# A fixed-point selective-scan block: layer-norm and squaring work moved from VectorE to ScalarE, the chain's places moved, and the chunk loop written out

## The chip, the cores and the metric

One core of a Trainium2 chip runs the whole kernel. The metric is the device time in microseconds of one execution. The kernel before takes 2224.51 us (median of 3 runs, 2222.97 to 2225.69); the profiled execution took 2224.48 us.

## The reference

The block is an adaptive layer norm, a selective-scan ("Mamba"-like) attention branch solved as a fixed point, and a mixture-of-experts branch behind it. Only the fixed point matters here. With 2 sequences of 1024 tokens and 256 inner channels, each of nine evaluations does:

```python
def fp_step(y_prev):
    x_tilde = (x - y_prev) @ W_mix.T + y_prev
    bc = _shift1(y_prev) @ W_bc.T
    Bt = bc_normalize(B0 + bc[..., :D_STATE])      # v / max(|v|, eps)
    Ct = bc_normalize(C0 + bc[..., D_STATE:])
    y = _selective_scan(x_tilde, delta, A, Bt, Ct, D)   # h = exp(dt*A)*h + dt*u*b ; y = h.c + D*u
    return layer_norm(y)
y_star = fori_loop(0, 8, lambda i, y: y + 0.99 * (fp_step(y) - y), 0)
y = fp_step(y_star)
```

All arrays are float32. The state h has 256 x 16 = 4096 rows, that is 32 tiles of 128 partitions.

## The kernel before

The 1024 tokens are worked in 4 chunks of 256 tokens (NC = 4). In each chunk the 9 evaluations of the two sequences b = 0, 1 make 18 **slots** (UC = 18), alternating between the sequences, so that while sequence b is scanned, the chain between two evaluations of the other sequence is worked. 4 chunks of 18 slots are 72 slots. Slot 0 and slot 17 of a chunk are written out; the 16 slots between them are a hardware loop of 8 turns (`Fori(0, EV - 1)`) of two slots each. Around that, the first three chunks are themselves turns of a hardware loop, `Fori(0, NC - 1)`, and the fourth is a second copy of the code.

What the engines do in one slot:

- **VectorE (DVE)** runs 32 scans of 128x256 (L885), tiles 0 to 31. Between them it issues the steps of the chain; each step is put behind one tile by a table of places (D_STATS, D_AGGR, ... at the top of the file: 7, 8, 9, 12, 14, 14, 14, 18, 18, 22).
- **GpSimd (POOL)** multiplies each group of 4 scanned tiles by C (L382) and keeps the last column (L385). The ring `hring` has 4 slots of 4 tiles.
- **TensorE (PE)** transposes the inputs `U` of two tiles into a bank of `ups` (L1308, a ring of 4 banks), starts y with the skip term D*u (L1280), sums the products over the states (L1287), and in the chain transposes y back (L1320, `back_y`), transposes the normalised y forth (L1329, `forth_n`), and does the products with W_bc (L1246) and W_mix (L1239, L1251).
- **ScalarE (ACT)** forms U = v*B (L469, 32 instructions a slot), evicts y (L524), takes roots (L531, L480), and forms Bn, cexp and crep of the next slot.

The chain from one evaluation of a sequence to its next, with the semaphore that each step waits for: `yTs` (ACT) - `back_y` (PE) - `stats`, `aggregate` (DVE) - `sd` = root of the variance (ACT, L531, waits l_agg) - `normalise` (DVE L841 reciprocal, L844 two subtract-and-multiply, waits l_sd) - `forth_n` (PE, waits l_n) - `update` (DVE L852, waits n_T) - `mix_y` (PE, waits y_new) - `bc_copy` (DVE L785, waits bc_mm) - `bc_square` (L792) - `bc_sum` (L796) - ssf, sdb (ACT L478, L480, waits bc_ok) - `inverse` (DVE L808) and `v_mixed` (L813) - Bn, cexp (ACT) - `rep_c` (PE) - crep (ACT). Every engine works its instructions strictly in the order in which they are written.

Between two chunks stands a stretch without scans: softplus for the next chunk (DVE, L932 to L939), the last layer norm, the gating with z, the output product, and the decays (ACT L511) from the banks that PE transposes (L1391). The first slot of a chunk then waits for those.

Of the kernel before, what the change touches and what calls it, by code (L numbers as in the profile page):

```python
# [66 lines left out]
def adaln_block_kernel(nc, hidden, WinT, WxT, Wdt9, AlogS, WbcT, WzyT, WmixT, chanT, WoutT,  # L67
                       Ws1, bs1T, Ws2, bs2, We1, be1T, We2, be2, Wr, br, cT, wmod, consts, out):
    ctx = ExitStack()
    with ctx:  # L70
# [290 lines left out]
        def _(pool):  # L361
# [25 lines left out]
            with pool.Fori(0, NC) as c:  # L387
# [66 lines left out]
        def _(act):  # L454
# [59 lines left out]

            def slot(u, b, i, nth=None, last=False, nxt=True, ahead=None):
# [14 lines left out]
                act.wait_ge(l_agg, w * 2 + 2)  # L530
                A(sd[:, 0:NT], mv[:, 0:NT, 1], ACT.Sqrt, bias=EPS).then_inc(l_sd, 1)  # L531
# [74 lines left out]
            def chunk(c, more):  # L606
# [148 lines left out]
        def _(dve):  # L755
# [229 lines left out]
            def chunk(c, more):  # L985
# [715 lines left out]
```

## Time and profile before

The page of the profiled execution (2224.48 us; its span from the first to the last instruction is 2222.7 us):

| engine | busy us | share of the span | instructions |
|---|---|---|---|
| PE (matmul) | 1686.8 | 76% | 13914 |
| DVE | 2033.2 | 91% | 3917 |
| ACT | 1471.3 | 66% | 3758 |
| POOL | 1593.5 | 72% | 1293 |

The granted TensorE clock was 0.967 of full speed in the mean. The chain that ended last is put down to issue 32%, PE 22%, POOL 19%, DVE 18%, ACT 4%. The costliest groups are POOL L382 (1362.5 us busy), DVE L885, the scans (1519.9 us), and ACT L469 (895.4 us). DVE is the engine that is nearly always busy. Its longest waits over the whole span lie outside the steady slots. A busy time counts overlapped instructions once, so two that follow each other closely cost less than twice their mean.

### The profile page before, as it was taken

What the parts mean: (1) busy time and instruction counts of PE and PEld (TensorE: products, weight loads), DVE (VectorE), ACT (ScalarE), POOL (GpSimd) and SP (SyncE); (2) the same over time, 40 slices, a digit from 0 to 9 for tenths busy, and PEclk for the clock granted to TensorE, in tenths of its full rate; (3) what the DMA queues carried; (4) which work ended last, traced back from release to release, by engine and by line L of the source; (5) the groups of instructions that cost most, each with busy time, mean ns of one, the idle gap of its engine ahead of it and who ended that gap; (6) DMA issues with size and microseconds to landing.
All of it is one profiled execution on the core that took longest, in us unless ns stands there. A gap on an engine that the chain in (4) does not pass through costs nothing.

```text
span 2222.7 us, 47439 instructions
## 1 busy us (share of the span) xinstructions
PE 1686.8 (76%) x13914; PEld 1210.5 (54%) x13914; DVE 2033.2 (91%) x3917; ACT 1471.3 (66%) x3758; POOL 1593.5 (72%) x1293
## 2 busy tenths in 40 slices
PE   3777777777777777777777777777777777776985
PEld 2555555554555555555555555555555555544774
DVE  4899999998799999998899999999899999996465
ACT  3877767766776767766777677766776777663354
POOL 0788777875688778874687778875777887782574
PEclk7999999998999999998999999999999999997998
DMA  5000000000000000000000000000000000005013
GB/s 49 1 1 0 0 0 0 0 0 1 2 1 0 0 0 0 0 0 2 1 1 0 0 0 0 0 0 1 1 0 0 0 0 0 0 0 161 23 50 90
DMA packets 58463, 21.39 MB, mean 10 GB/s; under 512 B 38934, under 2 KB 54956, under 8 KB 58380
## 3 DMA queue, kind: packets, MB, share of 16 engines
q1 hardware_dynamic: 55628, 14.74, 3.0%
q0 software_dynamic: 2752, 5.64, 1.0%
q8 instruction: 40, 0.66, 0.1%
q14 instruction: 43, 0.35, 0.1%
HBM read 15.46 MB, written 4.92 MB: 9 GB/s over the span
## 4 chain that ended last, share of the span: by engine, by line
issue 32%; PE 22%; POOL 19%; DVE 18%; ACT 4%; SPq 2%; DVEq 1%; DMA 1%; POOLq 1%; ACTq 0%
POOL gring L382 15%; DVE hring L885 9%; PE ups L1308 7%; PE yps L1287 5%; DVE xD L817 2%; PE mm L1320 2%; PE yps L1280 2%; DVE U L936 2%; SPq L299 2%; ACT decay L511 2%; POOL hcar L385 1%; ACT yTs L524 1%; POOL y_rows L430 1%; PE ups L1623 1%; POOL U L423 1%
## 5 line engine op out<-in xcount | busy, mean ns | idle before, releaser
L382 POOL TENSOR_TENSOR gring<-hring,crep 128x1024 f32<-128x1024 f32 x576 | 1362.5, 2365 | 413.9 <-DVE hring L885 350.1
L885 DVE TENSOR_TENSOR_SCAN hring<-decay,hcar,ups 128x256 f32<-128x256 f32 x2304 | 1519.9, 726 | 28.9 <-PE ups L1308 19.8
L469 ACT ACTIVATE U<-v,Bn 128x256 f32<-128x256 f32 x2176 | 895.4, 496 | 0.0
L1308 PE MATMUL ups<-ident,U 128*128 128x128 f32 x4608 | 645.9, 281 | 7.7 <-issue 6.5
L1308 PEld LDWEIGHTS ups<-ident,U 128*128 128x128 f32 x4608 | 508.8, 142 | 209.9 <-issue 186.1
L1287 PE MATMUL yps<-gring,sel 128*32 128x256 f32 x4608 | 371.7, 393 | 318.3 <-POOL gring L382 318.3
L1287 PEld LDWEIGHTS yps<-gring,sel 128*32 128x32 f32 x4608 | 91.6, 108 | 462.1 <-POOL gring L382 401.0
L483 ACT ACTIVATE Bn<-bcs,rn 128x16 f32<-128x16 f32 x144 | 36.4, 300 | 148.9 <-DVE rn L808 148.9
L1251 PE MATMUL mm<-imix,yT 128*128 128x256 f32 x544 | 134.2, 390 | 0.0
L492 ACT ACTIVATE crep<-mm 128x512 f32<-128x512 f32 x144 | 78.2, 595 | 69.1 <-PE mm L1267 69.1
L524 ACT ACTIVATE yTs<-yps 128x256 f32<-128x256 f32 x136 | 51.0, 375 | 104.5 <-PE yps L1287 104.5
L194 POOL TENSOR_TENSOR U<-v,Bn 128x1024 f32<-128x1024 f32 x16 | 39.4, 2490 | 108.2 <-DVE v L813 108.2
L385 POOL COPY hcar<-hring 128x4 f32 (+1 forms) x576 | 110.6, 192 | 0.0
L1251 PEld LDWEIGHTS mm<-imix,yT 128*128 128x128 f32 x544 | 98.2, 191 | 10.5
L486 ACT ACTIVATE cexp<-bcs,rn 128x512 f32<-128x512 f32 x144 | 94.9, 706 | 0.0
L1267 PE MATMUL mm<-ident,cexp 128*128 128x128 f32 x576 | 75.7, 275 | 18.4 <-ACT cexp L486 18.4
L478 ACT ACTIVATE ssf<-ss 128x4 f32<-128x4 f32 x72 | 14.8, 206 | 98.1 <-DVE ss L796 98.1
L1329 PE MATMUL mm<-ident,nrm 128*128 128x128 f32 x288 | 47.0, 286 | 42.6 <-DVE nrm L844 42.6
L1280 PE MATMUL yps<-ident,xD 128*128 128x128 f32 x576 | 78.6, 281 | 0.0
L1320 PE MATMUL mm<-ident,yTs 128*128 128x128 f32 x288 | 49.0, 295 | 36.5 <-ACT yTs L524 34.4
L1267 PEld LDWEIGHTS mm<-ident,cexp 128*128 128x128 f32 x576 | 65.6, 143 | 20.0 <-issue 15.6
L511 ACT ACTIVATE decay<-mm,Aneg 128x512 f32<-128x512 f32 x96 | 57.1, 717 | 26.6 <-PE mm L1391 26.4
(234 smaller groups left out, 1988.7 us busy)
## 6 DMA issues: line engine op xcount, KB each, us to landing
decay<-in_We SPq DMA_DIRECT2D x12, 384.0 KB, 7.1
decay<-in_We SPq DMA_DIRECT2D x12, 192.0 KB, 7.0
gring<-y_rows SPq DMA_DIRECT2D x8, 256.0 KB, 4.9
xmid<-in_hidden SPq DMA_DIRECT2D x8, 128.0 KB, 3.2
h_rows<-U SPq DMA_DIRECT2D x4, 256.0 KB, 2.3
out<-xmid SPq DMA_DIRECT2D x8, 128.0 KB, 1.9
U<-h_rows,nx POOLq DMA_INDIRECT x43, 2.8
y_rows<-U,nx POOLq DMA_INDIRECT x43, 2.3
```

The costliest lines, as they stand in the source:

```text
L382: nc.gpsimd.tensor_tensor(gring[:, g % 4, :, :], hring[:, g % 4, :, :], crep[:, b, q:q + 1, :].to_broadcast([128, 4, T]), ALU.mult).then_i ...
L385: nc.gpsimd.tensor_copy(car, hring[:, g % 4, :, T - 1]).then_inc(carried, 1)
L469: last = A(U[:, q, tt, :, 32 * n:32 * n + 32], v[:, b, tt, :].rearrange("p (k d) -> p k d", k=8), ACT.Copy, scale=Bn[:, b, tt, 4 * q + n:4 ...
L486: A(cexp[:, tt, :, :], bcs[:, tt, 1, :].rearrange("p (n o) -> p n o", o=1).to_broadcast([128, NS, 32]), ACT.Copy, scale=rn[:, tt, 1:2]).th ...
L511: last = A(decay[:, tile, :, :].rearrange("p b t -> p (b t)"), src, ACT.Exp, scale=Aneg[:, tile:tile + 1])
L885: last = V.tensor_tensor_scan(hring[:, g % 4, j, :], decay[:, tile, b, :], ups[:, (2 * g + k) % 4, (j % 2) * T:(j % 2 + 1) * T], car(tile, ...
L1251: last = MM(mm[:, 0, tt * DI:(tt + 1) * DI], yT[:, b, k, 1 + 128 * tt:129 + 128 * tt], imix[:, k, :], start=False, stop=(k == 1), skip_gro ...
L1267: last = TR(mm[:, q // 2, (q % 2) * T + 128 * tt:(q % 2) * T + 128 * tt + 128], cexp[:, tt, 4 * q:4 * q + 4, :].rearrange("p n d -> p (n d ...
L1280: MM(yps[:, blk, 128 * tt:128 * tt + 128], xD[:, b, tt, 128 * blk:128 * blk + 128], ident[:, :], start=(tt == 0), stop=False, skip_group_c ...
L1287: last = MM(yps[32 * j:32 * j + 32, g % 2, 0:T], sel[:, :], gring[:, g % 4, j, :], start=False, stop=(g // 2 == 3), skip_group_check=True)
L1308: last = TR(ups[:, (2 * g + k) % 4, (j % 2) * T + 128 * tt:(j % 2) * T + 128 * tt + 128], U[:, q, tt, 4 * blk + j, :], ident[:, :])
L1320: last = TR(mm[:, 0, tt * DI + 128 * blk:tt * DI + 128 * blk + 128], yTs[:, blk, 128 * tt:128 * tt + 128], ident[:, :])
```

## The change

Five things are changed, and the order of the rest stays.

1. ScalarE normalises y: `normalise` on DVE keeps only the reciprocal; ScalarE computes -mean, then -mean*rs for each of the two token tiles, and then Identity(rs*y + (-mean*rs)) from PSUM, twice.
2. ScalarE squares bc: `bc_square` goes from DVE to the head of `c_tiles` on ScalarE.
3. Later places: D_UPDATE 12 to 13, D_COPY 14 to 16, D_SUM 14 to 17, D_INVERSE and D_INPUTS 18 to 20, D_DX 22 to 23; on PE `forth_n` goes behind the reduction of its group, (3, 1) to (3, 2).
4. The four skip-term products of each block (L1280) are issued with is_transpose.
5. The loop over the chunks is written out for DVE, ACT, PE and POOL: the same code four times in a row, the inner loop of 8 turns still a loop in each.

In the diff below the first two hunks are the tables of places, the next three are ScalarE (`root` and `normalise` stand in every slot and for the last y of a chunk), then follow VectorE's `normalise`, TensorE's skip term and the loop as VectorE has it; ScalarE and TensorE have it alike, and GpSimd had `Fori(0, NC)`.

```diff
-P_BACK, P_FORTH, P_MIX, P_REP = ((1, 2), (3, 1), (4, 1), (7, 0))
+P_BACK, P_FORTH, P_MIX, P_REP = ((1, 2), (3, 2), (4, 1), (7, 0))
-D_STATS, D_AGGR, D_NORM, D_UPDATE, D_COPY, D_SQUARE, D_SUM, D_INVERSE, D_INPUTS, D_DX = \
-    (7, 8, 9, 12, 14, 14, 14, 18, 18, 22)
+D_STATS, D_AGGR, D_NORM, D_UPDATE, D_COPY, D_SUM, D_INVERSE, D_INPUTS, D_DX = \
+    (7, 8, 9, 13, 16, 17, 20, 20, 23)
...
             def c_tiles(vu, b):
+                act.wait_ge(m_step, vu + 1)
+                A(sq[:, :, :, :], bcs[:, :, :, :], ACT.Square).then_inc(sq_ok, 1)
                 act.wait_ge(bc_ok, vu + 1)
...
+            def root(w):
+                act.wait_ge(l_agg, w * 2 + 2)
+                A(sd[:, 0:NT], mv[:, 0:NT, 1], ACT.Sqrt, bias=EPS).then_inc(l_sd, 1)
+                A(negm[:, :], mv[:, 0:NT, 0], ACT.Copy, scale=-1.0).then_inc(l_neg, 1)
+            def normalise(w):
+                act.wait_ge(l_neg, w + 1)
+                act.wait_ge(l_rs, w + 1)
+                for tt in range(NT):
+                    A(nmr[:, tt:tt + 1], negm[:, tt:tt + 1], ACT.Copy, scale=rs[:, tt:tt + 1]).then_inc(l_nmr, 1)
+                for tt in range(NT):
+                    act.wait_ge(l_nmr, w * NT + tt + 1)
+                    A(nrm[:, tt, :], mm[:, 0, tt * DI:(tt + 1) * DI], ACT.Identity, bias=nmr[:, tt:tt + 1],
+                      scale=rs[:, tt:tt + 1]).then_inc(l_n, 1)
...
-                act.wait_ge(l_agg, w * 2 + 2)
-                A(sd[:, 0:NT], mv[:, 0:NT, 1], ACT.Sqrt, bias=EPS).then_inc(l_sd, 1)
+                root(w)
+                normalise(w)
...
             def normalise(w):
                 dve.wait_ge(l_sd, w + 1)
                 V.reciprocal(rs[:, 0:NT], sd[:, 0:NT]).then_inc(l_rs, 1)
-                dve.wait_ge(l_rs, w + 1)
-                for tt in range(NT):
-                    V.tensor_scalar(nrm[:, tt, :], mm[:, 0, tt * DI:(tt + 1) * DI], mv[:, tt, 0:1], rs[:, tt:tt + 1],
-                                    ALU.subtract, ALU.mult).then_inc(l_n, 1)
...
                        MM(yps[:, blk, 128 * tt:128 * tt + 128], xD[:, b, tt, 128 * blk:128 * blk + 128], ident[:, :],
-                           start=(tt == 0), stop=False, skip_group_check=True)
+                           start=(tt == 0), stop=False, is_transpose=True, skip_group_check=True)
...
-            with dve.Fori(0, NC - 1) as c:
-                chunk(c, True)
-            chunk(NC - 1, False)
+            for c in range(NC):
+                chunk(c, c < NC - 1)
```

On VectorE, in the first slot of the inner loop, from the step behind tile 9 to the update, these rows stood in a row before (`nrm` is the normalised y, `yT` its update, a SCALAR_TENSOR_TENSOR with `hring` is one scan):

```order
L841 RECIPROCAL rs<-sd 128x2 [waits l_sd]
L844 TENSOR_SCALAR nrm<-mm,mv,rs 128x256 [waits l_rs]
L844 TENSOR_SCALAR nrm<-mm,mv,rs 128x256
L880 REGISTER_ALU
L885 ISA [waits u_ok]
L885 SCALAR_TENSOR_TENSOR hring<-decay,hcar,ups 128x256
L885 ISA
L885 SCALAR_TENSOR_TENSOR hring<-decay,hcar,ups 128x256
L880 REGISTER_ALU
L885 ISA [waits carried,u_ok]
L885 SCALAR_TENSOR_TENSOR hring<-decay,hcar,ups 128x256
L852 SCALAR_TENSOR_TENSOR yT<-mm,damp,gy 128x256 [waits gy_ok,n_T]
```

and stand there now, from the same step:

```order
L856 RECIPROCAL rs<-sd 128x2 [waits l_sd]
L891 REGISTER_ALU
L896 ISA [waits u_ok]
L896 SCALAR_TENSOR_TENSOR hring<-decay,hcar,ups 128x256
L896 ISA
L896 SCALAR_TENSOR_TENSOR hring<-decay,hcar,ups 128x256
L891 REGISTER_ALU
L896 ISA [waits carried,u_ok]
L896 SCALAR_TENSOR_TENSOR hring<-decay,hcar,ups 128x256
L896 ISA
L896 SCALAR_TENSOR_TENSOR hring<-decay,hcar,ups 128x256
L863 SCALAR_TENSOR_TENSOR yT<-mm,damp,gy 128x256 [waits gy_ok,n_T]
```

The two `nrm` instructions are gone, and a fourth scan stands ahead of `yT`.

A little later on the same engine, from the copy of bc to its sum of squares, before (`bcs` is bc, `sq` its square, `ss` the sum):

```order
L785 TENSOR_TENSOR bcs<-mm,xm 128x64 [waits bc_mm]
L791 ISA
L792 TENSOR_TENSOR sq<-bcs 128x64 [waits m_step]
L795 REGISTER_ALU
L796 TENSOR_REDUCE ss<-sq 128x4 [waits m_step]
```

and now:

```order
L805 TENSOR_TENSOR bcs<-mm,xm 128x64 [waits bc_mm]
L896 ISA
L896 SCALAR_TENSOR_TENSOR hring<-decay,hcar,ups 128x256
L811 REGISTER_ALU
L812 TENSOR_REDUCE ss<-sq 128x4 [waits sq_ok]
```

The square is gone, and a scan stands between the copy and the sum, which now waits for ScalarE (sq_ok).

On ScalarE, in the same slot, from the root to the floor of the sum of squares, before (`sd` is the root, `U` the product v*B, `ssf` the floored sum):

```order
L530 ISA
L531 ACTIVATE sd<-mv 128x2 [waits l_agg]
L469 ACTIVATE U<-v,Bn 128x8x32 x4
L469 ACTIVATE U<-v,Bn 128x8x32 [waits u_ok]
L469 ACTIVATE U<-v,Bn 128x8x32 x7
L477 REGISTER_ALU
L478 ACTIVATE ssf<-ss 128x4 [waits bc_ok]
```

and now:

```order
L522 ACTIVATE sd<-mv 128x2 [waits l_agg]
L523 ACTIVATE negm<-mv 128x2
L530 ACTIVATE nmr<-negm,rs 128x1 [waits l_rs,l_neg]
L530 ACTIVATE nmr<-negm,rs 128x1
L532 REGISTER_ALU
L533 ACTIVATE nrm<-mm,nmr,rs 128x256 [waits l_nmr] x2
L471 ACTIVATE U<-v,Bn 128x8x32 x4
L471 ACTIVATE U<-v,Bn 128x8x32 [waits u_ok]
L471 ACTIVATE U<-v,Bn 128x8x32 x7
L479 REGISTER_ALU
L480 ACTIVATE sq<-bcs 128x64 [waits m_step]
L482 ACTIVATE ssf<-ss 128x4 [waits bc_ok]
```

ScalarE waits there for the reciprocal (l_rs) between the root and the next twelve `U`, and the square `sq` (waits m_step) stands behind them.

## Rows read from the trace of the kernel before

**Rows 1.** one steady slot; per engine busy us (instructions), then clock, DMA, GB/s
```profile
916.68:941.83 25.15, 19.57 (x172) 13.75 (x172) 25.02 (x48) 17.82 (x49) 19.97 (x17) 1.00 0.00 0
```

**Rows 2.** timeline of DVE, the same slot; start us, us, engine, line, operation
```profile
923.86 0.14 DVE L841 RECIPROCAL rs<-sd 128x2 f32<-128x2 f32 x1
...
924.95 2.01 DVE L885 TENSOR_TENSOR_SCAN hring<-decay,hcar,ups 128x256 f32<-128x256 f32 x3
926.88 0.85 DVE L852 SCALAR_TENSOR_TENSOR yT<-mm,damp,gy 128x256 f32<-128x256 f32 x2
927.65 1.37 DVE L885 TENSOR_TENSOR_SCAN hring<-decay,hcar,ups 128x256 f32<-128x256 f32 x2
929.05 0.23 DVE L785 TENSOR_TENSOR bcs<-mm,xm 128x64 f32<-128x64 f32 x1
929.31 0.23 DVE L792 TENSOR_TENSOR sq<-bcs 128x64 f32<-128x64 f32 x1
929.57 0.22 DVE L796 TENSOR_REDUCE ss<-sq 128x4 f32<-128x64 f32 x1
929.71 2.65 DVE L885 TENSOR_TENSOR_SCAN hring<-decay,hcar,ups 128x256 f32<-128x256 f32 x4
932.28 0.15 DVE L808 RECIPROCAL rn<-sdb 128x4 f32<-128x4 f32 x1
932.35 0.66 DVE L813 TENSOR_TENSOR v<-mm,delta 128x512 f32<-128x512 f32 x1
```

**Rows 3.** timeline of ACT, the same slot; the bracket is the wait before
```profile
923.35 0.20 ACT L531 ACTIVATE sd<-mv 128x2 f32<-128x2 f32 x1 [1.31 <-DVE mv L837]
923.46 4.88 ACT L469 ACTIVATE U<-v,Bn 128x256 f32<-128x256 f32 x12
929.83 0.21 ACT L478 ACTIVATE ssf<-ss 128x4 f32<-128x4 f32 x1 [1.48 <-DVE ss L796]
...
932.47 0.51 ACT L483 ACTIVATE Bn<-bcs,rn 128x16 f32<-128x16 f32 x2 [2.20 <-DVE rn L808]
```

**Rows 4.** timeline of PE, the same slot
```profile
921.86 1.06 PE L1280 MATMUL yps<-ident,xD 128*128 128x128 f32 x8
...
925.09 0.66 PE L1329 MATMUL mm<-ident,nrm 128*128 128x128 f32 x4 [0.58 <-DVE nrm L844]
...
928.04 0.98 PE L1246 MATMUL mm<-wbc,yT 128*128 128x32 f32 x8
...
931.32 1.09 PE L1308 MATMUL ups<-ident,U 128*128 128x128 f32 x8
```

**Rows 5.** groups of ACT: one shape, count, busy us and mean ns
```profile
L571 ACT ACTIVATE yT<-mm,chan 128x256 f32<-128x256 f32 x16 | 8.2, 561 | 17.6 <-PE mm L1329 17.6
```

**Rows 6.** timeline of DVE around the three chunk ends
```profile
552.40 0.69 DVE L965 TENSOR_TENSOR xmid<-yps,xmid 128x512 f32 x1 [0.86 <-PE yps L1505]
...
576.72 0.23 DVE L785 TENSOR_TENSOR bcs<-mm,xm 128x64 f32<-128x64 f32 x1 [5.14 <-PE mm L1246]
...
1051.04 0.69 DVE L965 TENSOR_TENSOR xmid<-yps,xmid 128x512 f32 x1 [0.86 <-PE yps L1505]
...
1074.77 0.23 DVE L785 TENSOR_TENSOR bcs<-mm,xm 128x64 f32<-128x64 f32 x1 [5.14 <-PE mm L1246]
...
1549.17 0.69 DVE L965 TENSOR_TENSOR xmid<-yps,xmid 128x512 f32 x1 [0.86 <-PE yps L1505]
...
1565.53 0.23 DVE L785 TENSOR_TENSOR bcs<-mm,xm 128x64 f32<-128x64 f32 x1 [5.14 <-PE mm L1246]
```

**Rows 7.** timeline of PE behind the first chunk's end
```profile
555.59 1.96 PE L1308 MATMUL ups<-ident,U 128*128 128x128 f32 x8 [3.34 <-issue]
```

**Rows 8.** timeline of PE, slot 17 of the first chunk
```profile
508.08 0.64 PE L1287 MATMUL yps<-gring,sel 128*32 128x256 f32 x8
```

**Rows 9.** timeline of DVE and ACT, the last norm of the first chunk
```profile
533.31 0.22 DVE L796 TENSOR_REDUCE ss<-sq 128x4 f32<-128x64 f32 x1
...
534.83 0.19 ACT L478 ACTIVATE ssf<-ss 128x4 f32<-128x4 f32 x1
```

More of the change, by code:

```diff
@@ L137, in adaln_block_kernel @@
         rs = sb("rs", [128, NTT])
+        negm = sb("negm", [128, NT])
+        nmr = sb("nmr", [128, NT])
         nrm = sb("nrm", [128, NT, DI])
@@ L385, in multiply @@
                     nc.gpsimd.tensor_copy(car, hring[:, g % 4, :, T - 1]).then_inc(carried, 1)
-            with pool.Fori(0, NC) as c:
+            for c in range(NC):
                 pool.wait_ge(bn_ok, c * UC + 1)
@@ L638, in chunk @@
                     xm_out(c + 1)
-                act.wait_ge(l_agg, (w + 1) * 2 + 2)
-                A(sd[:, 0:NT], mv[:, 0:NT, 1], ACT.Sqrt, bias=EPS).then_inc(l_sd, 1)
+                root(w + 1)
+                normalise(w + 1)
                 y_final(w + 1, 1)
@@ L664, in _ @@
             decay_start(0)
-            with act.Fori(0, NC - 1) as c:
-                chunk(c, True)
-            chunk(NC - 1, False)
+            for c in range(NC):
+                chunk(c, c < NC - 1)
             for c in range(NC):
@@ L787, in bc_copy @@
                                 xm[:, b * NT:(b + 1) * NT, DI:XW], ALU.add).then_inc(m_step, 1)
-            def bc_square(vu):
-                dve.wait_ge(m_step, vu * 2 + 1)
-                V.tensor_tensor(sq[:, :, :, :], bcs[:, :, :, :], bcs[:, :, :, :], ALU.mult).then_inc(m_step, 1)
             def bc_sum(vu):
-                dve.wait_ge(m_step, vu * 2 + 2)
+                dve.wait_ge(sq_ok, vu + 1)
                 V.tensor_reduce(ss[:, :, :], sq[:, :, :, :], AX.X, ALU.add).then_inc(bc_ok, 1)
@@ L861, in mixed @@
             def mixed(vu, b, nth):
-                return [(D_COPY, lambda: bc_copy(vu, b, nth)), (D_SQUARE, lambda: bc_square(vu)),
+                return [(D_COPY, lambda: bc_copy(vu, b, nth)),
                         (D_SUM, lambda: bc_sum(vu)),
@@ L995, in chunk @@
                 if more:
-                    ln1_stats(c + 1, False)
+                    ln1_stats(c + 1, True)
                 after = chain(w, 0, last=True)
                 if more:
-                    after = [(1, lambda: ln1_norm(c + 1, False)), (5, lambda: ln1_mod(c + 1))] + after
+                    after = [(1, lambda: ln1_norm(c + 1, True)), (5, lambda: ln1_mod(c + 1))] + after
                 scans(w + 1, 1, EV - 1, True, after=after)
@@ L1032, in chunk @@
                                     None, ALU.mult).then_inc(o_sc, 1)
-                residual(c, not more)
+                residual(c, True)
             ln1_stats(0, True)
@@ L1057, in _ @@
             dve.wait_ge(x_in, 16 * N_X)
-            with dve.Fori(0, NC - 1) as c:
-                chunk(c, True)
-            chunk(NC - 1, False)
+            for c in range(NC):
+                chunk(c, c < NC - 1)
             f_stats(NC - 1)
@@ L1519, in _ @@
                 delta_bank(0, k)
-            with pe.Fori(0, NC - 1) as c:
-                chunk(c, True)
-            chunk(NC - 1, False)
+            for c in range(NC):
+                chunk(c, c < NC - 1)
             def f_tokens(c):
```

5 lines of the change are left out of this document (2 added, 3 removed).

## The prediction

> **What bounds the kernel now.** I read the busy table first (DVE 91%, no other engine above 76%), then one steady slot as a window: in 25.15 us DVE is busy 25.02, PE 19.57, ACT 17.82, POOL 19.97, at full clock [rows 1]. So in the steady slots DVE is the bound, and an instruction taken from it is worth what it occupies there, as long as what it waited for still comes in time. There are 8 turns x 2 slots x 4 chunks = 64 steady slots. Then the timelines of DVE, ACT and PE over that slot [rows 2 to 4], to see what each step costs from its start to the start of the next, and how much slack each hand-over has; and last the ends of the chunks [rows 6, 7, 9], where DVE waits and the rest sets the time. All times below "at x" are us from the slot's start, 916.68 [rows 1]. A scan takes (932.28 - 929.71) / 4 = 0.64 [rows 2].
>
> **The steady slot, DVE.** Taken away: (a) the two normalising instructions. From the reciprocal to the next scan are 924.95 - 923.86 = 1.09; a reciprocal with nothing waiting for it costs 932.35 - 932.28 = 0.07 [rows 2], so 1.02. (b) The square, 929.57 - 929.31 = 0.26. (c) The copy of bc costs 0.26 (929.31 - 929.05) because the square waits for it; followed by a scan it should cost like the sum, 929.71 - 929.57 = 0.14, so 0.12. (d) A small wait: the two scans from 927.65 should end their turn at 928.93, the copy starts at 929.05 when PE's bc product ends (928.04 + 0.98 = 929.02) [rows 2, 4]; with the copy two places later this 0.12 goes. Together 1.52: a slot of 23.63 if nothing new waits.
>
> **The steady slot, what is late next.** ACT takes over, and works in order. The reciprocal still ends at 7.32 (923.86 + 0.14 - 916.68). ACT has the root done at 6.87 [rows 3]. The two nmr are tiny with a pointer scale, like Bn: a pair 0.51, so the second ends at about 7.86 [rows 3]. The two Identity from PSUM are the form of L571: 561 ns each, and 8.2 busy for 16, so a pair 1.02 [rows 5]. The first starts at about 7.77, the second ends at 8.79. Before, DVE's pair ended at about 8.35, since PE took it up at 925.09 [rows 4]. So nrm is 0.44 later. PE's four transposes last 0.66 [rows 4], n_T is there at about 9.5. DVE reaches the update at 7.25 + 4 x 0.64 = 9.81 (place 13): 0.3 of slack, no wait. Update 0.77 (927.65 - 926.88), three scans: the copy at 12.50. PE's bc product ended at 12.34 before; it follows the third quarter of U, which ACT now ends at 8.69 + 1.70 = 10.39 instead of 8.5 (4 of the 12 U of [rows 3]); PE's inputs of tiles 16 to 19 stood at 10.43 before, so they don't move. Fine, with 0.15 of slack.
>
> Then comes the one wait I expect. The twelve U take 4.88 [rows 3] and stand ahead of the square. They start at 8.69 now (6.78 before), so the square starts at 13.57 and ends at about 13.79 (an immediate-operand ACT instruction of this size is 0.20 to 0.21, [rows 3]). DVE is at the sum at 12.50 + 0.14 + 0.64 = 13.28. It waits 0.53. The bounds: 0 (U or norm overlap better, or the copy is what waits) and 1.0 (another 0.4 or so on the nmr and norm pieces, which have no row with both operands of one column). I take 0.53, as it comes from the nearest rows. Behind it: PE's inputs for tiles 20 to 23 stood at 14.64 [rows 4]; tile 20 now starts at 15.24, and the first bank of two tiles, half of the 1.09, is done at about 15.2. Nearly touching, which means that were the square earlier, PE would take 0.3 of the gain back. rn at place 20 comes at 15.9, sdb at about 14.6. ACT's other waits in the slot are 1.31 for mv, 1.48 for ss, 2.20 for rn [rows 3]; its new work is 0.11 + 0.41 + 0.92 + 0.2, about 1.6, on 17.82 of a slot of 24: it has room. POOL's 19.97 fits too [rows 1]. Slot: 23.63 + 0.53 = 24.16, a gain of 0.99. **64 x 0.99 = 63.4.**
>
> **Skip term as transposes.** Eight of them take the place of eight products of the same 128x128 shape; PE is idle for some 5 us of a slot [rows 1]. I cost it 0; the ends are -0.5 and +0.5 us a slot on PE, off the path either way, since PE's reductions wait for POOL.
>
> **First slot of a chunk.** There DVE waits 5.14 for PE's bc product at the copy [rows 6], and nothing of the change brings that product earlier or later. Two scans (1.28) now stand ahead of the copy and fall into the wait, and (b) and (c) give 0.38: 1.66 each, **4 x 1.66 = 6.6**.
>
> **The chunk loop written out.** From the residual to that copy: 576.72 - 552.40 = 24.32 at the first chunk end, 1074.77 - 1051.04 = 23.73 at the second, but 1565.53 - 1549.17 = 16.36 at the third [rows 6]. The same work, but the third runs straight into the second copy of the code, while at the first two the engines jump back to the head of the loop; PE then stands 3.34 with nothing to wait for ("issue") ahead of its first transposes [rows 7], and the rest of the excess follows from that start: PE, ACT's decays and the banks take turns. Written out, all three should be like the third: 7.96 + 7.37 = **15.3**. Bounds: 0, if the new code has to be loaded as slowly, and 17. The Trainium skill ("Runtime: NRT & Kernel Launch", Instruction fetch mechanics) says that instructions are prefetched in sequence only and that a taken branch out of the window stalls; by this rule the trace agrees, with 3.34 us on PE at a jump back.
>
> **What is lost at the chunk ends.** (1) Behind the last norm, DVE squared and summed bc of the next chunk at once (ss at 533.31). Now the square stands on ACT behind y_final: ssf stood at 534.83 directly behind that [rows 9]; the norm's 0.44 on top, and 0.2 for the square: the sum can start at about 535.5. DVE stands still for 2.2, and softplus, decays and all behind it are on the path. (2) In slot 17, PE's `forth_n` now stands behind a reduction of 0.64 [rows 8]; y_final, and with it the chain to the next softplus, comes up to 0.6 later, while DVE's saving there is eaten by waits for PE. 3 x (2.2 + 0.6) = **8.4 lost**. In the last chunk slot 17 gains 1.02 and its last norm loses 0.4: 0.6 gained.
>
> **Sum.** 63.4 + 6.6 + 15.3 + 0.6 - 8.4 = 77.5 us. The profiled execution took 2224.48, which is the median of the runs (2224.51) to 0.03: 2147.0 us.
>
> **Rivals.**
> - *No new wait* (0.2): the square comes in time, the slot is 23.63 to 23.8. Another 0.35 to 0.53 x 64 = 22 to 34: 2113 to 2125. For it: a single ACT instruction less would do. Against: the twelve U in front.
> - *ACT is later than I think* (0.17): nmr and norm pieces cost 0.3 to 0.6 more in all, the update waits for n_T and the sum for the square; the slot gains only 0.4 to 0.7. 2165 to 2185.
> - *Writing out brings nothing* (0.08): the pause of 3.34 is there at each piece of new code. Against: the third chunk end shows none. 2147 + 15 = 2162.
> - *Other side, ACT closes a ring* (0.04): ACT waits in turn for PE, DVE, PE and POOL; if its waits don't shrink as DVE quickens, the 1.6 of new work lengthens the slot itself. It decides once ACT's work (17.82 + 1.6 = 19.4) plus what it must wait exceeds 25.15, thus from 5.7 of waits that can't be hidden; it waits 7.3 in all now. A slot of 25.7 would give 64 x 0.55 - 14 = 21 slower: 2246. Against: four of its five waits are for steps tied to DVE's scans, which come earlier.
> - *The transposes are cheaper than the products* (0.05): at most all but a quarter of the skip term's 1.06 goes [rows 4], PE is 0.8 earlier behind it, and only where PE leads, in the first slots, does it count: 4 x 0.8 = 3 less, 2144. Against: PE's existing transposes of that shape take 1.09 for eight, as long as the eight products [rows 4]. The Trainium skill ("TensorE: Matmul & The Clock Gate", Terms) calls the transpose mode 4x faster for FP32; the rows don't bear this out for transposes of 128 columns.
>
> **The numbers.** The likeliest case is 2147 us, chance 0.46 for 2130 to 2160. The range, 2118 to 2170, takes in most of *no new wait* and the nearer part of *ACT later*, and leaves out about 0.2. About 0.2% (4.5 us) is what a measurement can tell from no change: faster 0.95, same 0.01, slower 0.04.
>
> **What would show each step.** A steady slot of 24.2 us with DVE's only wait ahead of the sum (ss <- ACT sq, about 0.5) and none ahead of yT or bcs; ACT's square directly behind twelve U; three chunk ends of about 15.6 to 16.4 from residual to the first copy, with no "issue" of 3 us on PE; and a DVE wait of about 3.5 ahead of ss at the chunk ends, more than the net 2.2 because norm and square are no longer worked in it. The forecast is wrong if yT waits for n_T in each slot, if PE's inputs hold back the scans, or if the first turns of the written-out code pause.

## The result: faster by 2.3%, some 24 us less than forecast

The changed kernel takes 2171.36 us (median of 4 runs, 2169.34 to 2173.89), the kernel before 2225.1 beside it: a ratio of 0.9767 (95% interval 0.9755 to 0.9779). The forecast was 2147.0 with 2118 to 2170 as its range: the direction is right, and the time lies 1.4 us above the range. Of the 77.5 us expected, 53.7 came: the span fell from 2222.7 to 2169.0.

The busy times of the changed kernel, from the page of its profile:

```profile
PE 1669.6 (77%) x13626; PEld 1168.6 (54%) x13626; DVE 1949.6 (90%) x3701; ACT 1581.6 (73%) x4190; POOL 1593.1 (73%) x1293
```

DVE's busy time fell by 83.6 us, more than the span, so DVE now waits for 30 us more. The longest sums of DVE's waits in the changed kernel (us in total, times, longest) say for what:

```profile
DVE ss L812 <- ACT sq L480: 39.8, 72, 3.6
...
DVE hring L896 <- PE ups L1318: 29.4, 78, 1.5
...
DVE bcs L805 <- PE mm L1256: 9.4, 4, 2.4
```

The sum `ss` waits for ScalarE's square in all 72 slots, which was forecast. The second row was not: the scans wait 78 times for PE's transposed inputs, where it was 17 times before. The steady slot, in the columns of [rows 1]:

```profile
915.14:939.71 24.57, 19.31 (x168) 13.22 (x168) 23.88 (x45) 19.35 (x54) 19.98 (x18) 1.00 0.00 0
```

It is 24.57 us long, not 24.16, and DVE is busy for 23.88 of it. That is 0.41 too much in this slot. Over the 64 steady slots it comes to 23.7 us (0.37 a slot), which is the whole miss. To set it against the forecast I split the span at DVE's copies of bc (`bcs`), of which each chunk has 17:

| part | before | after | change | forecast |
|---|---|---|---|---|
| 64 steady intervals from copy to copy | 1610.2 | 1570.5 | -39.7 | -63.4 |
| 3 intervals over a chunk's end | 96.2, 95.41, 88.14 | 89.53, 89.16, 88.95 | -12.1 | } |
| up to the first copy | 77.95 | 77.44 | -0.5 | } -14.1 |
| from the last copy on | 254.8 | 253.4 | -1.4 | } |

Outside the steady slots the sum is right to 0.1 us; inside them 23.7 us are missing. Now the same step by step: DVE in the slot that starts at 915.14, the changed kernel's answer to [rows 2].

```profile
924.94 0.86 DVE L863 SCALAR_TENSOR_TENSOR yT<-mm,damp,gy 128x256 f32<-128x256 f32 x2
925.71 2.02 DVE L896 TENSOR_TENSOR_SCAN hring<-decay,hcar,ups 128x256 f32<-128x256 f32 x3
927.64 0.20 DVE L805 TENSOR_TENSOR bcs<-mm,xm 128x64 f32<-128x64 f32 x1
927.76 0.74 DVE L896 TENSOR_TENSOR_SCAN hring<-decay,hcar,ups 128x256 f32<-128x256 f32 x1
928.92 0.22 DVE L812 TENSOR_REDUCE ss<-sq 128x4 f32<-128x64 f32 x1 [0.42 <-ACT sq L480]
929.13 1.39 DVE L896 TENSOR_TENSOR_SCAN hring<-decay,hcar,ups 128x256 f32<-128x256 f32 x2
930.78 0.75 DVE L896 TENSOR_TENSOR_SCAN hring<-decay,hcar,ups 128x256 f32<-128x256 f32 x1 [0.27 <-PE ups L1318]
```

The upper part is as forecast: `yT` at 9.80 from the slot's start (9.81 forecast) and the copy at 12.50 (12.50), both without a wait, and the sum at 13.78 after a wait of 0.42 (13.81). Then comes the second bracket: the third scan behind the sum, tile 20, waits 0.27 for PE's `ups`. ScalarE, the answer to [rows 3]:

```profile
922.57 0.48 ACT L530 ACTIVATE nmr<-negm,rs 128x1 f32<-128x1 f32 x2 [0.45 <-DVE rs L856]
922.95 1.00 ACT L533 ACTIVATE nrm<-mm,nmr,rs 128x256 f32<-128x256 f32 x2
923.85 4.89 ACT L471 ACTIVATE U<-v,Bn 128x256 f32<-128x256 f32 x12
928.64 0.25 ACT L480 ACTIVATE sq<-bcs 128x64 f32<-128x64 f32 x1
```

The normalising starts at 7.81 (7.77 forecast), its pair takes 1.00, the twelve U take 4.89, and the square ends at 13.75 (13.79). ScalarE does to a few hundredths what was read for it. And PE, the answer to [rows 4]:

```profile
920.33 0.60 PE L1290 MATMUL yps<-ident,xD 128*128 128x128 f32 x4
...
925.68 1.09 PE L1318 MATMUL ups<-ident,U 128*128 128x128 f32 x8 [0.15 <-ACT U L471]
...
927.41 1.97 PE L1261 MATMUL mm<-imix,yT 128*128 128x256 f32 x8
929.32 0.64 PE L1297 MATMUL yps<-gring,sel 128*32 128x256 f32 x8
929.89 1.09 PE L1318 MATMUL ups<-ident,U 128*128 128x128 f32 x8
```

PE transposes the bank of tiles 20 and 21 at 929.89, which is 14.75 from the slot's start (14.64 forecast), behind 1.97 us of products with W_mix and a reduction. The eight transposes of that row fill two banks, four each. The scan of tile 20 starts at 930.78, 0.89 after the bank's first transpose; the forecast let it start when half of the row was done, after 0.55. That the bank came 0.11 later has its reason further up in the same list: the transposes of tiles 16 to 19 wait 0.15 for ScalarE's third quarter of U and start at 10.54, where the forecast left them at 10.43.

The first chunk's end, DVE in the changed kernel, against [rows 6, 9]:

```profile
524.58 0.22 DVE L812 TENSOR_REDUCE ss<-sq 128x4 f32<-128x64 f32 x1 [3.57 <-ACT sq L480]
...
543.56 0.69 DVE L976 TENSOR_TENSOR xmid<-yps,xmid 128x512 f32<-128x512 f32 x1 [0.75 <-PE yps L1515]
...
556.48 0.75 DVE L896 TENSOR_TENSOR_SCAN hring<-decay,hcar,ups 128x256 f32<-128x256 f32 x1 [1.39 <-ACT decay L515]
559.59 0.23 DVE L805 TENSOR_TENSOR bcs<-mm,xm 128x64 f32<-128x64 f32 x1 [2.36 <-PE mm L1256]
```

From the residual (`xmid`) to the copy it is 16.03 now (24.32 before), and the sum waits 3.57 for the square that stands behind the last norm and y_final (about 3.5 forecast).

### The profile page after: what moved, and what is told of

The parts are those of the page before. It is cut to its first block, busy times and chain, and to the rows that moved or that the text cites. A ratio compares the mean times of both kernels' runs of the same rounds, so it can differ in the third digit from the quotient of the medians.

```text
span 2169.0 us, 46361 instructions
## 1 busy us (share of the span) xinstructions
PE 1669.6 (77%) x13626; PEld 1168.6 (54%) x13626; DVE 1949.6 (90%) x3701; ACT 1581.6 (73%) x4190; POOL 1593.1 (73%) x1293
## 4 chain that ended last, share of the span: by engine, by line
PE 32%; DVE 20%; issue 18%; POOL 14%; ACT 11%; DVEq 2%; SPq 2%; DMA 1%; POOLq 0%; ACTq 0%
PE ups L1318 12%; DVE hring L896 12%; POOL gring L384 10%; PE yps L1297 6%; PE mm L1261 5%; ACT U L471 5%; ACT nrm L533 3%; PE mm L1256 2%; PE mm L1330 2%; DVE U L947 2%; SPq L301 2%; DVEq L896 2%; DVE xD L832 1%; POOL y_rows L432 1%; ACT nmr L530 1%
## 5 line engine op out<-in xcount | busy, mean ns | idle before, releaser
L1297 PE MATMUL yps<-gring,sel 128*32 128x256 f32 x4608 | 372.4, 393 | 253.4 <-POOL gring L384 253.4
L522 ACT ACTIVATE sd<-mv 128x2 f32<-128x2 f32 x72 | 14.6, 203 | 92.8 <-DVE mv L852 92.6
L1212 DVE SCALAR_TENSOR_TENSOR xm<-ups,gring,xT 128x128 f32<-128x128 f32 x129 | 37.3, 345 | 39.4 <-ACT xT L727 39.4
L533 ACT ACTIVATE nrm<-mm,nmr,rs 128x256 f32<-128x256 f32 x144 | 72.0, 549 | 0.0
```

Of the source, the lines that this page charges most:

```text
L533: A(nrm[:, tt, :], mm[:, 0, tt * DI:(tt + 1) * DI], ACT.Identity, bias=nmr[:, tt:tt + 1], scale=rs[:, tt:tt + 1]).then_inc(l_n, 1)
L1297: last = MM(yps[32 * j:32 * j + 32, g % 2, 0:T], sel[:, :], gring[:, g % 4, j, :], start=False, stop=(g // 2 == 3), skip_group_check=True)
```

## The experiments

The first four ran on one chip beside one another, and the kernel before ran beside each group (2222.2 to 2225.1 us). "Slot" is the median interval from copy to copy in the steady slots, "chunk ends" the three intervals over an end, both from the traces.

**One part alone: the loop written out.** The kernel before, with this edit only (PE, ScalarE and GpSimd alike; helpers that took the chunk's number from the loop take it as a constant):

```diff
-            with dve.Fori(0, NC - 1) as c:
-                chunk(c, True)
-            chunk(NC - 1, False)
+            for c in range(NC):
+                chunk(c, c < NC - 1)
```

> The kernel before with only the chunk loop written out; all steps, places and engines as before. Theory (the jump back to the head of the chunk loop costs 7.96 and 7.37 us at the first two chunk ends, the third has none): 15.3 us faster, 2209.2, with each chunk end like the third before, 88.1 us from the last copy of bc in a chunk to the first of the next. Rival (new code has to be loaded at each chunk anyway, and the gain seen at the first two chunk ends of the changed kernel, 6.7 and 6.3, comes from the moved steps): within 3 us of before, chunk ends of 95 to 96.

Measured: 2205.52 us, ratio 0.9923 (0.9906 to 0.9939), 17.9 us less. The slot stays at 25.15; the chunk ends are 86.98, 86.49 and 88.10, that is 9.2, 8.9 and 0.0 less. The gain is at the two ends where the engines jumped back, and PE's 3.34 of "issue" [rows 7] is gone: its first transposes behind the end now come without a wait (550.52 below is that line; the columns are those of [rows 4]).

```profile
550.52 1.04 PE L1306 MATMUL ups<-ident,U 128*128 128x128 f32 x8
```

So this term was somewhat larger than the 15.3 forecast. The pause is only a part of it. Here is the stretch behind the pause in the kernel before, and the same stretch here (stretch, length, busy us of PE, its weight loads, DVE, ACT and POOL, then the granted clock):

```profile
555.59:560.00 4.41, 3.67 (x16) 3.27 (x17) 2.66 (x4) 0.56 (x1) 0.52 (x1) 0.50 0.02 6
```

```profile
550.50:558.00 7.50, 6.38 (x53) 5.43 (x52) 6.77 (x11) 5.97 (x11) 5.56 (x5) 1.00 0.01 3
```

In the kernel before PE comes out of the pause at the lower of its two clocks (1.2 GHz, granted 0.50), and stays there until 563.5: its eight transposes take 1.96 [rows 7], not 1.04. From the first transposes to the fifth bank of decays pass 9.60 us there (555.59 to 565.19) and 5.15 here (550.52 to 555.67), so 4.45 of the 7.96 excess lie behind the pause. No run separates the low clock from a second pause of 0.73 in that stretch.

The changed kernel's chunk ends lie 2.6, 2.7 and 0.9 above these although its copy starts the interval 1.28 later: 9.9 us in all are lost between the last copy and the first one, by the norm and the square on ScalarE, the later transposes, and also DVE's waits at the end of slot 16; 8.4 were forecast. No run splits the 9.9.

**Does the sum's wait cause the miss?** In the changed kernel ScalarE works twelve U between the norm and the square. With the root one group later there are eight:

```diff
-A_C, A_END, A_COPY, A_ROOT, A_NORM = (2, 4, 4, 5, 6)
+A_C, A_END, A_COPY, A_ROOT, A_NORM = (2, 4, 4, 6, 6)
```

> The changed kernel, with ScalarE's four U of the sixth eighth ahead of the root and the norm instead of behind them, so that only eight U stand between norm and square. The changed kernel's slot is 24.57 us, with DVE waiting 0.42 to 0.52 for the square and then 0.27 to 0.37 for PE's inputs of tile 20. Theory A (the two waits cover each other: with the square early, DVE only gets sooner to the inputs, which PE has no sooner): the wait for the square goes, the wait for the inputs grows to 0.7 to 0.9, slot 24.3 to 24.5, total 2153 to 2170. Theory B (the square is the bound and the wait for the inputs is a small one of its own): slot 24.0, total 2136. Rival C: the root is later by 0.3, so that the reciprocal and the update wait: no gain or slower.

Measured: 2144.20 us (0.9644, 0.9628 to 0.966), slot 24.20. DVE in a steady slot:

```profile
915.76 0.20 DVE L805 TENSOR_TENSOR bcs<-mm,xm 128x64 f32<-128x64 f32 x1
...
916.53 0.20 DVE L812 TENSOR_REDUCE ss<-sq 128x4 f32<-128x64 f32 x1
916.64 1.38 DVE L896 TENSOR_TENSOR_SCAN hring<-decay,hcar,ups 128x256 f32<-128x256 f32 x2
918.46 0.75 DVE L896 TENSOR_TENSOR_SCAN hring<-decay,hcar,ups 128x256 f32<-128x256 f32 x1 [0.44 <-PE ups L1318]
```

and PE at the bank of tiles 20 and 21:

```profile
917.58 1.09 PE L1318 MATMUL ups<-ident,U 128*128 128x128 f32 x8
```

The wait at the sum is gone; the wait at tile 20 has grown from 0.27 to 0.44, and again the scan starts 0.88 after the bank's first transpose. The slot falls by 0.37, between the two theories, and neither has the reason. The edit does a second thing: ScalarE now ends the third quarter of U earlier, so PE's transposes of tiles 16 to 19 no longer wait for it, and all behind them comes earlier.

```profile
913.42 1.04 PE L1318 MATMUL ups<-ident,U 128*128 128x128 f32 x8
```

From the slot's start the bank of tile 20 comes at 14.37 instead of 14.73, and tile 20's scan at 15.26 instead of 15.62 (medians of the 64 steady slots). That 0.36 is the gain. The square's wait ended ahead of the bank in any case, so its going by itself brings nothing.

**Does PE's bank cause it?** The products with W_mix leave their place ahead of that bank and go behind it:

```diff
-            def mix_y(vu, b):
+            def mix_bc(b):
...
                 last.then_inc(bc_mm, 1)
+            def mix_w(b):
                 for tt in range(NT):
...
                 last.then_inc(mix_mm, 1)
+            def mix_y(vu, b):
+                mix_bc(b)
+                mix_w(b)
...
-                            mix_y(w + 2, b)
-                        return {P_BACK: [back], P_FORTH: [forth], P_MIX: [again], P_REP: [lambda: rep_c(w + 2, b)]}
+                            mix_bc(b)
+                        return {P_BACK: [back], P_FORTH: [forth], P_MIX: [again], (5, 0): [lambda: mix_w(b)], P_REP: [lambda: rep_c(w + 2, b)]}
```

> The changed kernel, with PE's four W_mix products (1.97 us) moved from directly behind the bc products to between the two banks of inputs of tiles 20 to 23, so that the first of these banks is ready some 2 us earlier. Theory A: the wait for PE at tile 20 (0.27 to 0.37) goes, the wait for the square stays: slot 24.2, total 2148. If v (place 20) then waits for the W_mix products, some 0.2 of it comes back: 2160. Theory B (PE's inputs are late because of something ahead of the bc products): slot 24.5, no change, 2171.

Measured: 2146.88 us (0.9658, 0.9642 to 0.9674), slot 24.19. This is the time that the forecast gave for a slot with the wait for the square as its only one, and the trace shows just that:

```profile
916.48 0.22 DVE L812 TENSOR_REDUCE ss<-sq 128x4 f32<-128x64 f32 x1 [0.42 <-ACT sq L480]
916.69 2.03 DVE L896 TENSOR_TENSOR_SCAN hring<-decay,hcar,ups 128x256 f32<-128x256 f32 x3
```

Three scans run through behind the sum; only the 0.42 at the sum is left. That the bank is what cost the missing 24 us is thereby shown: with it out of the way the kernel gains 24.5.

**Both edits together.**

> The changed kernel with both edits: U of the sixth eighth ahead of the root, and the W_mix products between the two banks of inputs of tiles 20 to 23. Theory A (two waits in a row that cover each other): only both together give the whole 0.96 us of a slot, slot 23.6 to 23.9, total 2109 to 2128, clearly more than the sum of the two alone if the first alone gives little. Theory B (independent waits): the gains of the two alone add up.

Measured: 2107.93 us (0.9485, 0.9469 to 0.95), slot 23.65.

```profile
922.85 0.19 DVE L812 TENSOR_REDUCE ss<-sq 128x4 f32<-128x64 f32 x1
922.96 2.02 DVE L896 TENSOR_TENSOR_SCAN hring<-decay,hcar,ups 128x256 f32<-128x256 f32 x3
```

DVE doesn't wait anywhere in the slot, and 23.65 is the 23.63 that the forecast worked out "if nothing new waits". Alone the edits brought 0.37 and 0.38, together 0.92. Two things must be there before tile 20 can be scanned: DVE must have got past the sum, and the bank must be ready. The later of the two sets the slot. With both late, only the later one costs anything, and when it goes, the other one is left.

**The skip term as products again.** The changed kernel, with `is_transpose=True` taken out of the skip term alone:

> The changed kernel with the skip term as products again, not as transposes. The trace of the changed kernel shows the skip term as 4 instructions in 0.60 us, the kernel before as 8 in 1.06. Theory A (PE waits 0.4 us for GpSimd directly behind it, so the slot doesn't see it): slot 24.57 as with transposes, at the chunk heads 0.5 us each, total 2171 to 2174. Theory B (PE's lateness at tile 20 passes through from there): slot 24.57 + 0.46 = 25.0, total about 2199.

Measured: 2170.78 us (0.9762, 0.9749 to 0.9775), slot 24.56: no difference from the changed kernel. PE in the steady slot:

```profile
920.16 1.06 PE L1290 MATMUL yps<-ident,xD 128*128 128x128 f32 x8
```

As products the skip term is eight records in 1.06 us, as transposes four in 0.60 (920.33 above). PE's 0.46 is covered, as PE waits for GpSimd ahead of a reduction soon behind it (0.40 at 922.92 in the changed kernel; with the products that wait is gone). The Trainium skill ("TensorE: Matmul & The Clock Gate", Terms) calls the transpose mode 4x faster for FP32; here it is 1.8x on this group, and none of it reaches the time.

**The old places.** Is it the places that make the room? The changed kernel with the table of before:

```diff
-P_BACK, P_FORTH, P_MIX, P_REP = ((1, 2), (3, 2), (4, 1), (7, 0))
+P_BACK, P_FORTH, P_MIX, P_REP = ((1, 2), (3, 1), (4, 1), (7, 0))
-    (7, 8, 9, 13, 16, 17, 20, 20, 23)
+    (7, 8, 9, 12, 14, 14, 18, 18, 22)
```

> The changed kernel with the places of the kernel before: update 12, copy and sum 14, inverse and v 18, xD 22, and on PE the transposes of the normalised y ahead of the reduction. ScalarE still normalises and squares. Theory (the later places are what makes room for ScalarE's later results): the update waits 0.4, the copy about 1 for the bc products, the sum another 1 for the square behind twelve U; slot 25.9 to 26.1, total about 2260, slower than the kernel before. Rival (the places matter little, as ScalarE's late results hold the slot at the same time wherever DVE waits for them): slot 24.6, total 2171.

Measured: 2271.10 us (1.0211, 1.0195 to 1.0226), slot 26.02, slower than the kernel before. The slot is as the theory had it; its total of about 2260 was 11 too low. DVE in the slot:

```profile
919.71 0.88 DVE L863 SCALAR_TENSOR_TENSOR yT<-mm,damp,gy 128x256 f32<-128x256 f32 x2 [0.31 <-PE mm L1339]
...
922.98 0.23 DVE L805 TENSOR_TENSOR bcs<-mm,xm 128x64 f32<-128x64 f32 x1 [1.10 <-PE mm L1256]
923.93 0.22 DVE L812 TENSOR_REDUCE ss<-sq 128x4 f32<-128x64 f32 x1 [0.72 <-ACT sq L480]
```

The update waits for PE's `n_T`, the copy for the bc product, the sum for the square: 2.13 of idle time where 1.28 of work was taken away (25.15 - 1.28 + 2.13 = 26.00). Less work on the engine that bounds the kernel makes it slower here, for it is taken out of a chain that DVE then has to wait for.

**The square back on DVE.** The changed kernel; the square stands on DVE ahead of the sum, behind tile 17:

```diff
-                act.wait_ge(m_step, vu + 1)
-                A(sq[:, :, :, :], bcs[:, :, :, :], ACT.Square).then_inc(sq_ok, 1)
...
+                dve.wait_ge(m_step, vu + 1)
+                V.tensor_tensor(sq[:, :, :, :], bcs[:, :, :, :], bcs[:, :, :, :], ALU.mult).then_inc(sq_ok, 1)
```

> The changed kernel with the square of bc back on VectorE, behind tile 17 directly ahead of the sum; ScalarE still normalises. Theory (in the changed kernel the square on ScalarE costs DVE more in waiting, 0.52 a slot and 3.6 at each chunk end, than the 0.26 it saves): the wait for the square goes, DVE then waits some 0.8 for PE's inputs of tile 20, slot 24.2 to 24.6, and the chunk ends are 2 us shorter each: 2140 to 2165. Rival (the square's move was a gain as such): slower than the changed kernel, 2171 + 64 x 0.26 = 2188.

Measured: 2185.27 us (0.9826, 0.9811 to 0.9841), slot 24.91. This missed the expectation, and the trace has the reason in one row. DVE, then GpSimd, at the same place:

```profile
910.25 1.13 DVE L810 TENSOR_TENSOR sq<-bcs 128x64 f32<-128x64 f32 x1
911.41 0.22 DVE L812 TENSOR_REDUCE ss<-sq 128x4 f32<-128x64 f32 x1
...
913.63 0.66 DVE L828 TENSOR_TENSOR v<-mm,delta 128x512 f32<-128x512 f32 x1
```

```profile
908.93 2.36 POOL L384 TENSOR_TENSOR gring<-hring,crep 128x1024 f32<-128x1024 f32 x1 [0.76 <-DVE hring L896]
...
913.16 2.36 POOL L384 TENSOR_TENSOR gring<-hring,crep 128x1024 f32<-128x1024 f32 x1 [1.74 <-DVE hring L896]
```

The square takes 1.13 us, where the same instruction took 0.23 before [rows 2]. It starts inside a GpSimd multiplication and ends at 911.38, GpSimd's at 911.29. With 1.16 instead of 0.26 for the square the slot would be 23.63 + 1.16 = 24.79; 24.91 was measured, so 0.12 is left over. The trace has the same in all steady slots: 64 of the 72 squares start inside a GpSimd multiplication, and each of them ends 0.08 to 0.09 behind it; the other 8 take 0.20 to 0.23. In the kernel before none of the 72 starts inside one (the square at 929.31 falls into a pause of GpSimd), and all take 0.22 to 0.23. The next kernel tests whether the length depends on the start.

**The same, one tile later.** Square and sum at place 18, where less of GpSimd's instruction is left:

```diff
-    (7, 8, 9, 13, 16, 17, 20, 20, 23)
+    (7, 8, 9, 13, 16, 18, 20, 20, 23)
```

> As the kernel with the square back on VectorE, but square and sum one place later (behind tile 18 instead of 17). There the square took 1.13 to 1.19 us instead of 0.22, and it ended with the GpSimd multiplication that ran beside it (908.93 + 2.36 = 911.29 against 910.25 + 1.13 = 911.38). Theory (a VectorE product of two SBUF operands waits for the GpSimd instruction in flight): started 0.64 later against the same multiplication, it lasts 0.4 to 0.6 us, and the slot falls from 24.91 to 24.3 to 24.6, total 2145 to 2168. Rival (the length comes with the square itself in this kernel, as from ScalarE's traffic or the copy just ahead): 1.13 to 1.19 again, total 2185.

Measured: 2164.51 us (0.9737, 0.9721 to 0.9753), slot 24.57. DVE and GpSimd:

```profile
927.44 0.55 DVE L810 TENSOR_TENSOR sq<-bcs 128x64 f32<-128x64 f32 x1
928.03 0.22 DVE L812 TENSOR_REDUCE ss<-sq 128x4 f32<-128x64 f32 x1
```

```profile
925.56 2.36 POOL L384 TENSOR_TENSOR gring<-hring,crep 128x1024 f32<-128x1024 f32 x1 [0.74 <-DVE hring L896]
```

This is as the theory had it. The square starts 0.64 later in the slot's order and now takes 0.55, ending at 927.99, again 0.07 behind the end of GpSimd's instruction (927.92) as the rows are rounded; in the trace all 64 that start inside one end 0.08 to 0.09 behind it. The groups of the 72 squares (duration in ns, least, median, greatest) at place 17 and at place 18:

```profile
L810 DVE TENSOR_TENSOR sq<-bcs x72: 198/1192/1206, 40.6 to 1930.2; 128x64 f32<-128x64 f32 x72
```

```profile
L810 DVE TENSOR_TENSOR sq<-bcs x72: 197/551/572, 40.6 to 1910.7; 128x64 f32<-128x64 f32 x72
```

In the kernel before the median was 225. The length follows the end of GpSimd's instruction, not the work. The product `v<-mm,delta` at 913.63 in the kernel above, which has one operand in PSUM, runs beside a GpSimd multiplication (from 913.16) in the 0.66 that it took before [rows 2]. The Trainium skill ("SBUF — State Buffer", Who interferes with whom) says that a DVE instruction with two inputs in SBUF contends with a GpSimd instruction that reads SBUF, and one with at most one such input, outside the two-port modes, doesn't; by this rule both traces agree.

The slot is as long as the changed kernel's, 24.57, and DVE waits 0.26 for PE at tile 20: the bank comes at 14.73 in both kernels and sets the slot in both. So the square's move to ScalarE gains nothing against this place while the bank is late. (Without the bank's wait this slot would be about 23.63 + 0.59 = 24.22.) At the chunk ends DVE's own square is ahead (86.56, 86.59, 86.25, together 8.2 less), and so this kernel is 6.9 us faster than the changed one.

**The norm back on DVE.** The changed kernel, with the two subtract-and-multiply instructions on DVE as before and the square left on ScalarE:

```diff
-                A(negm[:, :], mv[:, 0:NT, 0], ACT.Copy, scale=-1.0).then_inc(l_neg, 1)
...
-                normalise(w)
...
+                for tt in range(NT):
+                    V.tensor_scalar(nrm[:, tt, :], mm[:, 0, tt * DI:(tt + 1) * DI], mv[:, tt, 0:1], rs[:, tt:tt + 1],
+                                    ALU.subtract, ALU.mult).then_inc(l_n, 1)
```

> The changed kernel with the two normalising instructions back on VectorE (they cost it 1.02 a slot); the square stays on ScalarE, the places stay. Theory (the changed kernel trades the 1.02 for 0.96 of new waits, the square behind the norm and PE's inputs): both waits nearly go, the slot is 24.6 to 24.8, total 2165 to 2185, about as fast as with the norm on ScalarE. Rival (the norm's move is what the changed kernel gains in the slot): slot 25.5, total 2171 + 64 x 1.02 = 2236.

Measured: 2194.63 us (0.9874, 0.9857 to 0.989), slot 24.97. That is a miss too, between the theory and its rival.

```profile
911.42 0.84 DVE L864 SCALAR_TENSOR_TENSOR yT<-mm,damp,gy 128x256 f32<-128x256 f32 x2
...
914.89 0.18 DVE L809 TENSOR_REDUCE ss<-sq 128x4 f32<-128x64 f32 x1
...
916.61 0.75 DVE L897 TENSOR_TENSOR_SCAN hring<-decay,hcar,ups 128x256 f32<-128x256 f32 x1 [0.25 <-PE ups L1319]
```

The sum now has no wait, but the wait at tile 20 stays at 0.25: the update comes 1.0 later on DVE, so PE's bc and W_mix products and the bank behind them come later too. 23.63 + 1.02 for the norm + 0.32 for that wait and its hand-over = 24.97. Of the 1.02 that the norm occupied on DVE, its move is worth 0.40 a slot in the changed kernel, which is what the bank moves (15.13 to 14.73); the rest is taken by the waits.

The kernels side by side, medians of the 64 steady slots, times from the start of the slot's first scan:

| kernel | bank of tile 20, first transpose | scan of tile 20 | slot |
|---|---|---|---|
| changed kernel | 14.73 | 15.62 | 24.56 |
| root one group later | 14.37 | 15.26 | 24.20 |
| W_mix behind the bank | 12.92 | 15.27 | 24.19 |
| both edits | 12.56 | 14.73 | 23.65 |
| square on DVE, place 17 | 14.73 | 16.00 | 24.91 |
| square on DVE, place 18 | 14.73 | 15.62 | 24.57 |
| norm on DVE | 15.13 | 16.02 | 24.97 |

From tile 20's scan on, every slot lasts another 8.9 us. In the four kernels in which DVE waits there (first, second, sixth and seventh row) the scan starts 0.89 after the bank's first transpose, whatever stands ahead of it on DVE. In the other three the bank is ready and DVE comes later. The kernel before is of that kind too (14.64 and 16.90), so none of its rows shows the hand-over.

**A version beyond both.** The kernel with both edits, where at a chunk's end ScalarE squares ahead of y_final instead of behind it:

```diff
+                if more:
+                    square((c + 1) * UC)
...
-                    c_tiles((c + 1) * UC, 0)
+                    c_tiles((c + 1) * UC, 0, squared=True)
```

> The kernel with both edits (U of the sixth eighth ahead of the root, W_mix products between the banks), and in addition, at the three chunk ends, ScalarE squares bc ahead of y_final instead of behind it. Theory (DVE's wait of 3.6 us for the square at each chunk end is on the path, and 1.9 of it goes, as the square then stands directly behind the norm): 3 x 1.9 = 5.7 us faster than with both alone, 2102; the wait becomes 1.7. Rival (ScalarE's order, with the silu and the copies of delta behind it, sets the decays): 0 to 2 us faster, 2106 to 2108.

Measured: 2102.99 us (0.9456, 0.9441 to 0.947). The three chunk ends are 86.37, 85.92 and 85.06, together 5.2 less than in the kernel with both edits (87.10, 88.47, 87.01), and DVE's wait at the first end fell from 3.57 in that kernel to 1.57, as the theory had it:

```profile
507.58 0.22 DVE L818 TENSOR_REDUCE ss<-sq 128x4 f32<-128x64 f32 x1 [1.57 <-ACT sq L479]
```

This is the fastest version: 5.4% below the kernel before, 3.1% below the changed one.

## Why the prediction was wrong in its size, step by step

- *1.52 a slot taken off DVE*: right. With both new waits away the slot is 23.65, forecast 23.63.
- *Update and copy without a wait*: right to 0.01 in their times. ScalarE's norm pieces, which had no row of their own before, were right to 0.04.
- *One new wait of 0.53, at the sum for the square*: the wait is there, 0.42 of idle time, with the sum at 13.78 instead of 13.81. But it isn't the only one, and in the changed kernel it isn't the one that sets the slot.
- **The step that failed** is the sentence on the bank of tiles 20 to 23: "half of the 1.09, done at about 15.2. Nearly touching". The hand-over was costed at nothing. The scan started 0.89 after the bank's first transpose, not 0.55 (0.88 in the second experiment), and the bank came 0.11 later than read from before, for another hand-over costed at nothing: ScalarE's third quarter of U, done at 10.39 in the forecast, was to let PE start at 10.43, and PE started at 10.54. Together 14.75 + 0.89 = 15.64 for tile 20 instead of 15.24. That is 0.40, and the slot is longer by 0.41. The third experiment took this one wait away and got 24.19 and 2146.88. The forecast had no row of this hand-over to read, as DVE came 2.25 behind the bank in the kernel before.
- *"Were the square earlier, PE would take 0.3 of the gain back"*: too mild. The bank was already the later of the two, so an earlier square by itself gives nothing, and PE takes all of it back; the kernel with the square on DVE at place 18 shows it (no wait for the square, same bank, same slot). The 0.37 of the second experiment came from the bank's being earlier.
- *Loop written out, 15.3*: a size somewhat low, 17.9 by the medians and 18.2 by the intervals. That the pause of 3.34 hung on the jump back is shown; why a jump costs it isn't. The forecast let "the rest of the excess" follow from the late start. It missed that PE ran at a granted clock of 0.50 behind the pause, with eight transposes in 1.96 instead of 1.04.
- *Chunk ends, 8.4 lost*: 9.9 between the copies, with the forecast wait of 3.5 ahead of the sum. What is left for the first slots and the last chunk is 14.0 + 9.9 - 18.2 = 5.7, where 7.2 were forecast. So outside the steady slots three misses, +2.9, -1.5 and -1.5, cancel to 0.1, and that is luck.
- *First slot, 1.66 each*: two scans fall into the wait for PE's bc product, which fell from 5.14 to 2.36. The rest of that fall is no gain: DVE now waits 1.39 for the decays ahead of a scan that had stood behind the copy (556.48 above), a wait that the forecast didn't have.
- *Skip term at 0*: right in time. Wrong in its reason: I took it for eight transposes as long as the eight products. The eight records are four products, two records each, and as transposes they are four records in 0.60 instead of 1.06. So the rival's sentence that the rows don't bear out a faster transpose misread them.
- *The rivals*: the time falls between the bounds given for "ACT is later than I think", but not by its mechanism, for ScalarE was on time. What the forecast named as its own refutation, "if PE's inputs hold back the scans", is what happened.

One thing stays open: how the 0.89 between a bank's first transpose and the dependent scan divides into transposes, semaphore and start. No run varied it by itself.

## What to carry to other kernels

When the bounding engine is relieved, write down for each instruction behind the relieved place the time at which its last input arrives, the hand-over included, and read that hand-over from a row in which such a wait really ended; an input that is "nearly touching" has to be costed. Two waits in a row don't add up: what comes last sets the time, and the other is worth nothing until that one has gone. Here the bank alone was worth 0.38 a slot, the square's wait alone nothing, and both with the earlier U 0.92, so a wait that seems worthless alone should be tried with the other. And an edit can work by a way that was not meant: look at the arrival times after it, and not only at which wait has gone. Work moved off an engine needs its followers moved as well: the same move with the old places was 2.1% slower than doing nothing.

## What the runs showed of the hardware

The 128x64 square on DVE, both operands in SBUF, ends 0.08 to 0.09 us behind the GpSimd multiplication in which it starts: 0.23 us alone, 0.55 and 1.13 to 1.19 at two places beside it, in 64 slots each. A small instruction's cost is therefore a matter of its place, and the same square at place 18 instead of 17 was worth 20.8 us over the kernel (2185.27 to 2164.51). A longer product shows it at the chunk's end in the changed kernel, as it did before: `xD` takes 2.38 us there. Its like, `v`, of the same shape and with both operands in SBUF too, takes 0.68 just ahead of GpSimd's products, and `xD` with one operand in PSUM 0.67 in the slot. The last row shows the first two of GpSimd's four products.

```profile
534.95 0.68 DVE L828 TENSOR_TENSOR v<-xm,delta 128x512 f32<-128x512 f32 x1
...
539.65 2.38 DVE L832 TENSOR_TENSOR xD<-xm,Dbc 128x512 f32<-128x512 f32 x1
...
934.01 0.67 DVE L832 TENSOR_TENSOR xD<-mm,Dbc 128x512 f32<-128x512 f32 x1
```

```profile
535.78 5.70 POOL L196 TENSOR_TENSOR U<-v,Bn 128x1024 f32<-128x1024 f32 x2 [20.73 <-DVE v L828]
```

`xD` starts inside the second of them, which ends at 541.48, and ends at 542.03, 0.55 behind it. So it doesn't end with GpSimd's instruction as the small square nearly does; the greater part of its own 0.68 is still to be done. In both cases what follows GpSimd's end is 0.13 to 0.15 less than the product takes alone (0.68 - 0.55 and 0.23 - 0.08), an estimate from these rows. For `xD` this is read from rows alone; no run took GpSimd's part away.
